# Moving the issue of a small transfer from SyncE to ScalarE, and recutting the setup of a three-layer attention kernel

## The diff under test

ACT instead of SP issues the transfer of the row maxima, and does so at the end of its step, behind the copy of V. The setup is recut: POOL sets the special rows of slot 0 alone before its first step and those of slots 1 to 4 between its early steps, with the two future masks and `bias_rows` after slot 0; DVE clears two slots of `v_aug` first and the other four later, and `spread` slot 0 in two halves; the clears by ACT move one step later. The loads of `rows` (704 KB) and of the nine later weights (576 KB) move from SP's queue ahead of the steps to ACT's, behind its steps -2 and -1 (the first step is -5). SP's loads of `ctx` and the later loads of `x` move three steps on.

```diff
--- before.py
+++ after.py
@@ -208,6 +208,7 @@
         pool_zeros = sem("pool_zeros")
         dve_setup = sem("dve_setup")
         v_zeroed = sem("v_zeroed")
+        special_set = sem("special_set")
         zeroed = [sem(f"zeroed{i}") for i in range(SLOTS)]
         bias_in = sem("bias_in")
 
@@ -270,7 +271,8 @@
 
             return tail_norm(w, 2 if layer_of(w) == CROSS else 1)
 
-        N_POOL_EARLY, N_POOL_SETUP, N_DVE_SETUP = 1, 8, 4
+        N_IDENT, N_IOTA, N_POOL_SETUP, N_DVE_SETUP = 1, 2, 5, 4
+        N_SPECIAL_SETS, EARLY_V_SLOTS = 3, 2
 
         def v_slot(unit):
 
@@ -452,7 +454,7 @@
                 project_v(front)
                 transpose_o(u)
 
-            pe.wait_ge(pool_setup, N_POOL_EARLY)
+            pe.wait_ge(pool_setup, N_IDENT)
             front_transpose(0)
             project_qk(0)
             project_v(0)
@@ -507,6 +509,15 @@
                     act.wait_ge(last.sem, last(before))
                 nc.scalar.copy(negmax_T[:, :], nm_T_ps).then_inc(negmax_T_ready.sem, 1)
 
+            def put_negmax(u):
+                if not exists(u):
+                    return
+                i = slot_of(u)
+                act.wait_ge(negmax_T_ready.sem, negmax_T_ready(u))
+                act.dma_start(
+                    spread[NEGMAX_ROWS:NEGMAX_ROWS + 2, i, :, :, 0, :].rearrange("p j q s -> p (j q) s").bitcast(F32),
+                    negmax_T[:, :].bitcast(F32)).then_inc(negmax_done[i].sem, 16)
+
             def high_parts(f):
 
                 if not exists(f):
@@ -525,7 +536,7 @@
                 act.wait_ge(v_done.sem, v_done(f))
                 act.wait_ge(pv_done.sem, pv_done(plus(f, -V_SLOTS)))
                 if f < V_SLOTS:
-                    act.wait_ge(v_zeroed, 2)
+                    act.wait_ge(v_zeroed, 2 if f < EARLY_V_SLOTS else 4)
                 nc.scalar.copy(v_aug[:, v_slot(f), :, :].rearrange("p x (b c) -> p x b c", c=V_STEP)[:, :, :, 0:DK],
                                v_ps.rearrange("p (x b k) -> p x b k", b=PAIR, k=DK)).then_inc(v_ready.sem, 1)
 
@@ -542,6 +553,7 @@
                 evacuate_o(u)
                 high_parts(front)
                 evacuate_v(front)
+                put_negmax(plus(u, LOOK))
 
             def clear_spread(i):
                 nc.scalar.copy(spread[:, i, :, :, :, :].rearrange("p j q a s -> p (j q a s)"),
@@ -550,11 +562,18 @@
             act.wait_ge(warmed, 2)
             nc.scalar.copy(warm[:, 1:2], warm[:, 0:1])
             step(-AHEAD)
+            step(1 - AHEAD)
             clear_spread(1)
-            step(1 - AHEAD)
+            step(2 - AHEAD)
             clear_spread(3)
+            step(3 - AHEAD)
+            act.dma_start(rows_sb[:, :, :], rows.unsqueeze(0).broadcast_to([128, N_ROWS, D])).then_inc(rows_in, 16)
+            act.dma_start(fc1_bias_sb[:, :], fc1_bias).then_inc(rows_in, 16)
+            step(4 - AHEAD)
+            act.dma_start(w_sb[:, LAYERS:N_WEIGHTS, :], weights[:, LAYERS:N_WEIGHTS, :]).then_inc(weights_in_2, 16)
+            step(0)
             act.wait_ge(rows_in, 16 * 2)
-            for n in range(2 - AHEAD, UNITS + 2):
+            for n in range(1, UNITS + 2):
                 step(n)
 
 
@@ -764,27 +783,35 @@
                 tail_out(before_2, 5)
                 attention_out(u, 1)
 
-            def clear_spread(i):
-                nc.vector.memset(spread[:, i, :, :, :, :].rearrange("p j q a s -> p (j q a s)").bitcast(F32),
+            def clear_spread(i, js):
+                nc.vector.memset(spread[:, i, js, :, :, :].rearrange("p j q a s -> p (j q a s)").bitcast(F32),
                                  0.0).then_inc(zeroed[i], 1)
 
+            def clear_v(slots, done):
+                nc.vector.memset(v_aug[:, slots, :, :].rearrange("p b x c -> p (b x c)"), 0.0).then_inc(v_zeroed, 1)
+                dve.wait_ge(v_zeroed, done + 1)
+                nc.vector.memset(v_aug[:, slots, :, :].rearrange("p b x (h c) -> p (b x h) c", c=V_STEP)[:, :, DK:DK + 1],
+                                 1.0).then_inc(v_zeroed, 1)
+
             nc.vector.memset(ones[:, :], 1.0).then_inc(dve_setup, 1)
-            clear_spread(0)
-            dve.wait_ge(pool_setup, N_POOL_EARLY)
+            clear_v(slice(0, EARLY_V_SLOTS), 0)
+            dve.wait_ge(pool_setup, N_IDENT)
             nc.vector.tensor_copy(ident_r[:, :], ident[:, :]).then_inc(dve_setup, 1)
             nc.vector.tensor_copy(ident_b[:, :], ident[:, :]).then_inc(dve_setup, 1)
             nc.vector.tensor_reduce(head_mask[:, :], ident[:, :].rearrange("p (k h) -> p h k", h=H), AX_X,
                                     ALU.add).then_inc(dve_setup, 1)
+            clear_spread(0, slice(0, PAIR))
             step(-AHEAD)
-            nc.vector.memset(v_aug[:, :, :, :].rearrange("p b x c -> p (b x c)"), 0.0).then_inc(v_zeroed, 1)
-            dve.wait_ge(v_zeroed, 1)
-            nc.vector.memset(v_aug[:, :, :, :].rearrange("p b x (h c) -> p (b x h) c", c=V_STEP)[:, :, DK:DK + 1],
-                             1.0).then_inc(v_zeroed, 1)
+            clear_spread(0, slice(PAIR, BLOCKS))
+            dve.wait_ge(pool_setup, N_IOTA)
             step(1 - AHEAD)
-            clear_spread(2)
+            clear_v(slice(EARLY_V_SLOTS, V_SLOTS), 2)
+            step(2 - AHEAD)
+            clear_spread(2, slice(0, BLOCKS))
+            for n in range(3 - AHEAD, 0):
+                step(n)
             dve.wait_ge(rows_in, 16 * 2)
-            dve.wait_ge(pool_setup, N_POOL_SETUP)
-            for n in range(2 - AHEAD, UNITS + 3):
+            for n in range(0, UNITS + 3):
                 step(n)
 
 
@@ -858,52 +885,55 @@
                 tail_rstd(plus(u, -2))
                 zero_length(plus(u, AHEAD - 1))
 
+            def set_specials(i):
+
+                special = packed[SPECIAL:128, i, :, :, :].bitcast(F32)
+                nc.gpsimd.memset(special.rearrange("p q a s -> p (q a s)"), 0.0).then_inc(special_set, 1)
+                pool.wait_ge(special_set, N_SPECIAL_SETS * i + 1)
+                nc.gpsimd.memset(special[0:BLOCKS + 2, :, 1, :], 1.0).then_inc(special_set, 1)
+                pool.wait_ge(special_set, N_SPECIAL_SETS * i + 2)
+                nc.gpsimd.memset(special[0:BLOCKS, :, 0, :], -BIG).then_inc(special_set, 1)
+                pool.wait_ge(special_set, N_SPECIAL_SETS * i + 3)
+
             nc.gpsimd.memset(warm[:, :], 0.0).then_inc(warmed, 1)
             nc.gpsimd.memset(zero_sb[:, :], 0.0).then_inc(warmed, 1)
             nc.gpsimd.memset(ident[:, :], 0.0).then_inc(pool_zeros, 1)
             pool.wait_ge(pool_zeros, 1)
             nc.gpsimd.affine_select(out=ident[:, :], in_=ident[:, :], compare_op=ALU.not_equal, fill=1.0, base=0,
                                     pattern=[[-1, 128]], channel_multiplier=1).then_inc(pool_setup, 1)
-            nc.gpsimd.memset(bias_rows[:, :, :].rearrange("p a m -> p (a m)"), 0.0).then_inc(pool_zeros, 1)
+            nc.gpsimd.iota(iota_t[:, :], pattern=[[1, S]], base=0, channel_multiplier=0,
+                           allow_small_or_imprecise_dtypes=True).then_inc(pool_setup, 1)
+            nc.gpsimd.memset(minus_half[:, :], -0.5).then_inc(pool_setup, 1)
+            pool.wait_ge(pool_setup, 3)
+            pool.wait_ge(warmed, 2)
+            set_specials(0)
             nc.gpsimd.memset(future_s[:, :], 0.0).then_inc(pool_zeros, 1)
             nc.gpsimd.memset(future_t[:, :], 0.0).then_inc(pool_zeros, 1)
-            nc.gpsimd.iota(iota_t[:, :], pattern=[[1, S]], base=0, channel_multiplier=0,
-                           allow_small_or_imprecise_dtypes=True).then_inc(pool_setup, 1)
+            nc.gpsimd.memset(bias_rows[:, :, :].rearrange("p a m -> p (a m)"), 0.0).then_inc(pool_zeros, 1)
             pool.wait_ge(pool_zeros, 4)
             nc.gpsimd.affine_select(out=future_s[:, :], in_=future_s[:, :], compare_op=ALU.is_ge, fill=-BIG,
                                     base=0, pattern=[[-1, S]], channel_multiplier=1).then_inc(pool_setup, 1)
             nc.gpsimd.affine_select(out=future_t[:, :], in_=future_t[:, :], compare_op=ALU.is_ge, fill=-BIG,
                                     base=0, pattern=[[1, S]], channel_multiplier=-1).then_inc(pool_setup, 1)
-            nc.gpsimd.memset(minus_half[:, :], -0.5).then_inc(pool_setup, 1)
-            special = packed[SPECIAL:128, :, :, :, :].bitcast(F32)
-            pool.wait_ge(pool_setup, 5)
-            nc.gpsimd.memset(special.rearrange("p i q a s -> p (i q a s)"), 0.0).then_inc(pool_zeros, 1)
-            pool.wait_ge(pool_zeros, 5)
-            special = special.rearrange("p i q a s -> p (i q) a s")
-            nc.gpsimd.memset(special[0:BLOCKS + 2, :, 1, :], 1.0).then_inc(pool_setup, 1)
-            pool.wait_ge(pool_setup, 6)
-            nc.gpsimd.memset(special[0:BLOCKS, :, 1, :], 0.0).then_inc(pool_setup, 1)
-            pool.wait_ge(pool_setup, 7)
-            nc.gpsimd.memset(special[0:BLOCKS, :, 0, :], -BIG).then_inc(pool_setup, 1)
             pool.wait_ge(pool_setup, N_POOL_SETUP)
```

(44 more changed lines are left out.)

## The program it belongs to

```python
def _mha(x, kv, Wq, Wk, Wv, mask, causal):        # layers SELF and CROSS
    m = mask[:, None]
    Q, K, V = x@Wq * m, kv@Wk * m, kv@Wv * m      # per head
    energy = jnp.einsum('bhsk,bhtk->bhst', Q, K)
    lengths = jnp.sum(energy[:, :, 0, :] != 0, axis=-1)
    energy = jnp.where(cols >= lengths[..., None, None], -jnp.inf, energy)
    if causal:
        energy = jnp.where(cols[None, :] > cols[:, None], -jnp.inf, energy)
    score = jax.nn.softmax(energy / sqrt(dk), axis=-1)
    return jnp.einsum('bhst,bhtk->bhsk', score, V) * m

x1 = _layernorm(x + _mha(x, x, ..., mask0, causal=True), ln1_g, ln1_b)
x2 = _layernorm(x1 + _mha(x1, context, ..., mask1, causal=False), ln2_g, ln2_b)
z = jnp.maximum(x2 @ fc1_w.T + fc1_b, 0.0) * mask0
x3 = _layernorm(x2 + (z @ fc2_w.T + fc2_b) * mask0, ln3_g, ln3_b)
# OUTER: softmax attention of x3 to context with biases, output projection,
# residual, layer norm
```

## Where the time went without the edit

| | before |
|---|---|
| time, median of 3 runs | 380.44 us (380.07 to 380.92) |
| profiled execution: time / span | 381.81 us / 380.0 us |
| busy PE / PEld / DVE / ACT / POOL | 79% / 54% / 78% / 51% / 24% |
| DVE busy from 60 to 345 us | 239.5 of 285 us (84%) |
| granted PE clock, mean | 0.97 |
| chain that ended last | PE 24%, SP queue 23%, DVE 21%, DMA 15%, issue 9%, POOL 4% |
| `spread<-packed`, 192 issues | median 2.7 us from issue to landing |

### One profiled run, no edit

The page is one execution under the profiler, slowest core; times in us unless marked ns, Lnnn a source line. Parts: engine busy times, 40 slices in busy tenths (PEclk is TensorE's granted clock), DMA queues, the critical chain, the costliest instruction groups (busy, mean ns, idle before and its releaser), DMA issues.

```text
span 380.0 us, 9352 instructions
## 1 busy us (share of the span) xinstructions
PE 298.6 (79%) x2848; PEld 204.9 (54%) x2848; DVE 296.1 (78%) x1112; ACT 194.1 (51%) x484; POOL 89.4 (24%) x164
## 2 busy tenths in 40 slices
PE   2136799889789888879778889788888878888873
PEld 1123356456456656656555656556566666665552
DVE  7264568779779789788869799789998888978664
ACT  2451254455555564555545665465655546565461
POOL 9920001101102112121212121121222223242333
PEclk9999789999989999999989999999999999999897
DMA  7257626446456456456456456456464555646200
GB/s 212 57 146 204 151 84 149 118 129 155 118 141 142 119 141 144 119 141 142 123 136 143 129 141 150 118 132 175 114 164 132 157 148 123 160 139 152 110 18 27
DMA packets 51698, 50.35 MB, mean 132 GB/s; under 512 B 6209, under 2 KB 45250, under 8 KB 51650
## 3 DMA queue, kind: packets, MB, share of 16 engines
q1 hardware_dynamic: 51650, 49.77, 51.3%
HBM read 3.61 MB, written 1.05 MB: 12 GB/s over the span
## 4 chain that ended last, share of the span: by engine, by line
PE 24%; SPq 23%; DVE 21%; DMA 15%; issue 9%; POOL 4%; ACT 2%; POOLq 0%; DVEq 0%; ACTq 0%
DMA spread<-packed 15%; SPq L918 11%; SPq L944 10%; DVE negmax L591 10%; PE score L351 5%; PE attend L377 4%; PE qk_bank L317 3%; PE attend L380 2%; PE score L354 2%; PE attend L364 2%; PE o_bank L405 1%; PE o_bank L395 1%; PE qk_bank L314 1%; DVE xs L656 1%; DVE scaled L651 1%
## 5 line engine op out<-in xcount | busy, mean ns | idle before, releaser
L591 DVE TENSOR_REDUCE negmax<-score 128x4 f32<-128x512 f32 x192 | 130.6, 685 | 37.1 <-PE score L354 22.0
L481 ACT ACTIVATE probs<-attend 128x512 f32<-128x512 f32 x192 | 114.7, 601 | 39.6 <-PE attend L380 21.0
L351 PE MATMUL score<-spread,packed 128*128 128x512 f32 x192 | 98.9, 516 | 33.4 <-DMA spread<-packed 27.5
L377 PE MATMUL attend<-spread,packed 128*128 128x512 f32 x192 | 95.2, 497 | 0.7 <-ACT probs L481 0.7
L351 PEld LDWEIGHTS score<-spread,packed 128*128 128x128 f32 x192 | 38.7, 202 | 55.9 <-DMA spread<-packed 35.7
L508 ACT CAST negmax_T<-attend 32x128 fp32r<-32x128 f32 x48 | 12.2, 255 | 85.5 <-PE attend L364 85.5
L395 PE MATMUL o_bank<-probs,v_aug 128*32 128x128 f32 x1536 | 52.3, 277 | 0.0
L395 PEld LDWEIGHTS o_bank<-probs,v_aug 128*32 128x32 f32 x1536 | 39.1, 110 | 8.0 <-issue 3.7
L797 POOL TENSOR_TENSOR rstd<-var_eps,minus_half 128x1 f32<-128x1 f32 x32 | 18.7, 583 | 104.4 <-DVE var_eps L647 104.4
L377 PEld LDWEIGHTS attend<-spread,packed 128*128 128x128 f32 x192 | 37.9, 198 | 6.3 <-ACT probs L481 2.3
L612 DVE TENSOR_TENSOR parts<-qk_bank,parts 128x256 fp32r<-128x256 f32 x48 | 20.7, 431 | 21.8 <-ACT parts L520 21.3
(11 more groups left out here) (87 smaller groups left out, 489.7 us busy)
## 6 DMA issues: line engine op xcount, KB each, us to landing
spread<-packed SPq DMA_DIRECT2D x192, 128.0 KB, 2.7
packed<-parts SPq DMA_DIRECT2D x144, 128.0 KB, 3.4
out_dram<-xs SPq DMA_DIRECT2D x16, 64.0 KB, 1.7
spread<-negmax_T SPq DMA_DIRECT2D x48, 16.0 KB
rows_sb<-rows_dram SPq DMA_DIRECT2D x1, 704.0 KB, 6.0
w_sb<-weights_dram SPq DMA_DIRECT2D x1, 576.0 KB, 4.7
packed<-len_mask SPq DMA_DIRECT2D x32, 8.0 KB
xs<-x_dram SPq DMA_DIRECT2D x1, 512.0 KB, 4.6
```

Of the source, the lines that this page charges most:

```text
L351: last = nc.tensor.matmul(dst[:, :], packed[:, i, q, 0, :], spread[:, i, :, q, 1, :], start=True, stop=l != SELF)
L377: last = nc.tensor.matmul(dst[:, :], packed[:, i, q, 1, :], spread[:, i, :, q, 0, :], start=True, stop=l != SELF)
L481: nc.scalar.activation(probs[:, q, :], attend_bank[q % 2][:, :], ACT.Exp, scale=float(DK) ** -0.5).then_inc(exp_done.sem, 1)
L591: nc.vector.tensor_reduce(negmax[:, :].rearrange("p (j q) -> p j q", q=QUADS)[:, :, q], score_bank[q % 2][:, :].rearrange("p (j t) -> p j ...
```

## On the chip

Run time went down by 3.9%.

| | before | after |
|---|---|---|
| time, median | 380.68 us (380.07 to 385.33, 4 runs) | 367.59 us (363.53 to 368.81, 4 runs) |
| profiled execution: time / span | 381.81 / 380.0 us | 368.44 / 366.6 us |
| ratio after to before | | 0.961, 95% interval 0.950 to 0.972 |

The account below looks back on a forecast made before the run. The prediction took spread transfers held in SyncE's in-order queue and the setup's slot filling to bound the kernel: 380.4 - 15 - 9 = 356.4 us. It predicted 356.5 us, 8 in 10 between 345 and 370, with chance 0.93 of faster.

Parts of the forecast that it names:

- the steady part is held by SP's queue: Steady part: TensorE waits 19.5 us (60 to 340 us) for spread transfers queued behind the store of the maxima.
- ACT would hide the issue: End of ACT's step: the store adds 0.7 us per step, which ACT at 51% busy can hide.
- the rival that ACT's issue delays the exponentials: Follow-up's rival, ACT's step: 0.3 us and more in each of 48 steps, 382 us or more; no chance given.
- wait only for the attention matmuls: SP's packed and spread issues: freed of the store, they wait only for these matmuls, about 2 us earlier.
- 0.7 us of queue: SP's queue, each step: moving the store's issue to ACT saves this time, besides the 2 us earlier start.
- 15 of some 22 us of starvation: TensorE's wait for spread, scaled to 62 to 380 us: about 22 us, of which 15 us are taken as gain.
- VectorE, 84% busy, would soon bind: Steady part: VectorE becomes the next limit, so 15 us are forecast instead of 22.
- the setup brings 9 us: Setup: GpSimd fills one slot first instead of five, first_q 10 us earlier at about 7 us; 9 us after a 1 us take-back.
- less 1 for the 704 KB and 576 KB loads: Setup: these loads now meet the first spread transfers, which takes back 1 us of the 10 us gain.
- The strongest way to the other side: ACT's step: the store delays each next exponential by 0.7 us in 48 units, +34 us, 390 us; chance of slower 0.04.

## Review

### Why the prediction was right in direction and too large

The main cause of the 13.1 us (380.7 to 367.6): SP's in-order queue, which issues the transfers that feed the score matmuls, no longer stands at the store of the maxima. With that move alone the kernel took 370.2 us, 9.6 us less than the kernel before beside it (12.8 us by the two shortest of its four executions), and PE's wait for spread data from 60 to 340 us fell from 19.5 to 11.2 us. The rest is the new setup, which alone took 375.2 us, 4.7 us less. Both gains had been forecast too large, 15 us for the move and 9 us for the setup; the result lies inside the stated range because that was wide, 2.4 us from its slow end. In what follows the lead is how much earlier the maxima of a unit are copied out than in the kernel before.

- *That the steady part is held by SP's queue, and that ACT would hide the issue.* Right. With one transfer of about 0.6 us added to SP's queue in each unit the changed kernel took 390.8 us, with one left out 354.8 us. With ACT issuing two transfers instead of one at the end of its step it took 368.7 us, though PE's wait for the exponentials rose from 0.2 to 6.0 us, so the rival that ACT's issue delays the exponentials and the time with them is out there. It is not out elsewhere: with a packed transfer issued by ACT ahead of its copy of V, that wait went to 15.9 us and the time was 369.9 us.
- *That once freed, the packed issues "wait only for the attention matmuls", about 2 us earlier, plus 0.7 us of queue.* This step failed. SP's program has one more wait in front of these issues: the packed transfers carry the parts of the next front. PE projects that front behind the transpose of the maxima, so in the step read from the trace the parts are ready only 0.92 us behind the start of the maxima's copy. SP's longest wait changed from the maxima (23.3 us from 60 to 340 us) to the parts (31.6 us). The packed transfers began 1.23 us behind the maxima's copy instead of 1.84, and the spread issues ended about 1 us earlier (7.02 to 6.07), not 2.7.
- *That 15 of some 22 us of starvation would go, scaled over the whole run.* Too large for the same reason, and also in its reach. PE's wait for spread fell from 19.5 to 14.9 us, and only up to 245 us (16.4 to 9.3); behind that it rose (3.1 to 5.7). The lead grew by 9.0 us from unit 4 to unit 29 and by nothing from there on. The spread issues ended 1.1 us earlier in the mean for units 4 to 28, only 0.2 us for units 29 to 38, and no earlier for units 39 to 42, where no row mask stands in the queue any more: there the packed transfers began 1.44 to 1.53 us behind the maxima's copy before and 1.43 to 1.46 after, right behind the parts in both, so the store had cost nothing. Why units 29 to 38 gained so little is not shown. The forecast scaled a wait by time where it should have gone by unit.
- *That VectorE, 84% busy, would soon bind, and that the forecast is 15 us and not 22 for that.* Not so. With one packed transfer less in each unit and the same work for VectorE the time fell by a further 12.8 us, to 354.8 us, so VectorE was not what ended the gain.
- *That the setup brings 9 us: 10 from filling one slot first, less 1 for the 704 KB and 576 KB loads.* The first part was right and even stronger than forecast (`first_q` 11.1 us earlier, first score at 16.12 instead of 30.05 us, first maxima 10.7 us earlier). The take-back for these two loads fits too: by unit 3 the lead was 9.6 us, 1.1 less. The term that is missing is that of the late loads of `x` and `ctx`, which by the diff the change had moved on by four steps, and not three (two for the first of these loads of `x`). At unit 4 a spread transfer took 4.81 us to land, PE stood for most of the 4 us from 50 to 54 us, its granted clock was 0.57 from 54 to 58 us, and the lead fell to 5.4 us. With those loads issued one at a time the lead was 10.0 us at unit 4 and, at unit 10, 11.2 us where the changed kernel had 8.3; that kernel took 362.8 us.
- *The strongest way to the other side, 34 us for ACT's issue.* It did not happen: the doubled issue cost 1.1 us at most.

By the Trainium skill, page "DMA: Bandwidth & Descriptors", section "Issuing engines are not separate DMA queues", transfers issued from several engines share the same 16 DMA engines, and only the sequencer's time to start them is saved. The trace is in line with that: the spread transfers' median landing stayed at 2.7 to 2.8 us, and what was gained is time in SP's queue. The section adds that this time is usually small beside the transfer. Here it is not: the four spread issues take 2.46 us and land in 2.8 us.

What stays open: how much of the +23 us with one packed transfer more, and of the -13 us with one less, is queue, how much DMA traffic and how much clock; and why the move and the setup bring less together than the sum of each alone, 1 us less by the medians, and 3 us when the two longest executions with the move alone are left out and means are taken. Both are below the spread of the runs (363.5 to 368.8 us for the changed kernel, 365.1 to 373.5 with the move alone).

### What to carry to other kernels

An in-order issuing queue moves on to the next wait when one is taken away, so before forecasting a gain, list every semaphore that the instruction behind it waits for, with the time at which each is reached; the gain is the distance to the next latest one, here 0.6 us at the start of the packed transfers and 1 us at the end of the spread issues, and not 2.7. Ask it for each stretch of the run, since a wait can bind in one and be free in another. Bulk loads that a change moves can land in a stretch where compute depends on small transfers, so spread them out over steps (here worth 4.8 us), and look behind a stall for the clock: here 4 us at a granted clock of 0.57 followed one.

### What the runs showed of the hardware that was not expected

- In the changed kernel, after PE had been busy for 1.16 of 4 us (50 to 54), its granted clock was 0.57 in the next 4 us, although it was then busy throughout. With ACT issuing two transfers instead of one, PE was busy for 2.96 us in the same stretch and the clock stayed at 1.00; there PE stood a unit later, and by unit 10 the two runs' leads were 8.3 and 9.3 us. A reading at one unit had shown 5.4 against 9.0.
- SP waited for a transfer of 8 KB (the row mask) to land for 2.2 us in the mean and up to 2.9 us, in the run with the spread transfers ahead of the packed ones. A spread transfer of 128 KB landed in 2.0 us there (median) and in 2.8 us in the changed kernel.
- DVE's first `len_mask` operation on 16x128 took 2.43 us before (18.48 to 20.91), beside a POOL memset that ran from 17.32 to 20.84 us; the other 31 took 0.33 us or 0.34 us, and those of after 0.33 to 0.42 us. Nothing was run on that.
